# Target spans of 64 nodes instead of 128 in a graph network, and one comparison for the four one-hots of a visit

## The edit

`W = 64` takes the place of `P = 128` as the width of a visit's window: in the count of visits, in the one-hots, in the PSUM sums and in the additions to `acc`. The slabs that are loaded per visit stay 128 nodes. `build_hot` makes its four one-hots by one `tensor_tensor` over broadcast operands instead of four `tensor_scalar`; `low`, which stays 128 wide, likewise.

```diff
+W = 64
@@ setup_visits
-  tensor_scalar(end_i[:, :], end_i[:, :], 7, None, ALU.logical_shift_right)
+  tensor_scalar(end_i[:, :], end_i[:, :], 6, None, ALU.logical_shift_right)
-  scalar_tensor_tensor(out=base[:, :], in0=first[:, :], scalar=float(P), in1=base[:, :], ...)
+  scalar_tensor_tensor(out=base[:, :], in0=first[:, :], scalar=float(W), in1=base[:, :], ...)
@@ edges_gated_out; edges_relational alike
-  scalar_tensor_tensor(out=inside[:, :], in0=rel, scalar=float(1 - P), in1=rel, op0=ALU.add, op1=ALU.mult)
+  scalar_tensor_tensor(out=inside[:, :], in0=rel, scalar=float(1 - W), in1=rel, op0=ALU.add, op1=ALU.mult)
@@ edges_gated_in
-  hot = n.sb("hot", [P, R, K4, P])
+  hot = n.sb("hot", [P, R, K4, W])
-  sums = [n.ps(f"sums{b}", [P, P]) for b in range(2)]
+  sums = [n.ps(f"sums{b}", [P, W]) for b in range(2)]
-  at = acc[:, bass.ds(base, P)]
+  at = acc[:, bass.ds(base, W)]
-  for k in range(K4):
-      made = eng.tensor_scalar(low[:, t, k, :], net.iota[:, :], back[:, t, k, D:D + 1], None, ALU.is_equal)
-  made.then_inc(low_in[t], 1)
+  eng.tensor_tensor(low[:, t], bc(net.iota[:, :].unsqueeze(1), [P, K4, P]), bc(back[:, t, :, D:D + 1], [P, K4, P]),
+                    ALU.is_equal).then_inc(low_in[t], 1)
@@ build_hot
-  for k in range(K4):
-      place = net.rel[:, bass.ds(i * TV + b, 1), k:k + 1].rearrange("p v k -> p (v k)")
-      made = eng.tensor_scalar(hot[:, slot(b), k, :], net.iota[:, :], place, None, ALU.is_equal)
-  return made
+  places = net.rel[:, bass.ds(i * TV + b, 1), :].rearrange("p v k -> p (v k)")
+  mark(eng, net.marks)
+  return eng.tensor_tensor(hot[:, slot(b)], bc(net.iota[:, 0:W].unsqueeze(1), [P, K4, W]),
+                           bc(places.unsqueeze(2), [P, K4, W]), ALU.is_equal)
@@ edges_weighted; edges_gcn and edges_attention alike for hot and their PSUM sums
-  sums = [n.ps(f"sums{b}", [P, P]) for b in range(R)]
-  zs = [n.ps(f"zs{b}", [2 * H, P]) for b in range(R)]
-  out, out_z = n.sb("out", [P, R, P]), n.sb("out_z", [2 * H, R, P])
+  sums = [n.ps(f"sums{b}", [P, W]) for b in range(R)]
+  zs = [n.ps(f"zs{b}", [2 * H, W]) for b in range(R)]
+  out, out_z = n.sb("out", [P, R, W]), n.sb("out_z", [2 * H, R, W])
-  at = to[:, bass.ds(base, P)]
+  at = to[:, bass.ds(base, W)]
```

More of the change, by code:

```diff
@@ L488, in _ @@
                 steps.settle()
-                steps.done(eng.tensor_scalar(end_i[:, :], end_i[:, :], 7, None, ALU.logical_shift_right))
+                steps.done(eng.tensor_scalar(end_i[:, :], end_i[:, :], 6, None, ALU.logical_shift_right))
                 steps.settle()
@@ L519, in _ @@
                 table_steps.settle()
-                table_steps.done(eng.scalar_tensor_tensor(out=base[:, :], in0=first[:, :], scalar=float(P), in1=base[:, :],
+                table_steps.done(eng.scalar_tensor_tensor(out=base[:, :], in0=first[:, :], scalar=float(W), in1=base[:, :],
                                                           op0=ALU.mult, op1=ALU.add))
@@ L838, in _ @@
                         mark(eng, marks)
-                        eng.scalar_tensor_tensor(out=inside[:, :], in0=rel, scalar=float(1 - P), in1=rel, op0=ALU.add, op1=ALU.mult).then_inc(dve, 1)
+                        eng.scalar_tensor_tensor(out=inside[:, :], in0=rel, scalar=float(1 - W), in1=rel, op0=ALU.add, op1=ALU.mult).then_inc(dve, 1)
                         eng.tensor_copy(rows[:, s, :, D:D + 1], net.src_low[:, u4].unsqueeze(2)).then_inc(gated[s], 1)
@@ L1192, in build_hot @@
 def build_hot(net, eng, i, b, hot):
-    for k in range(K4):
-        place = net.rel[:, bass.ds(i * TV + b, 1), k:k + 1].rearrange("p v k -> p (v k)")
-        made = eng.tensor_scalar(hot[:, slot(b), k, :], net.iota[:, :], place, None, ALU.is_equal)
-    return made
+    places = net.rel[:, bass.ds(i * TV + b, 1), :].rearrange("p v k -> p (v k)")
+    mark(eng, net.marks)
+    return eng.tensor_tensor(hot[:, slot(b)], bc(net.iota[:, 0:W].unsqueeze(1), [P, K4, W]), bc(places.unsqueeze(2), [P, K4, W]), ALU.is_equal)
 def add_window(net, eng, i, b, lag, base, acc_sums, summed, sums_free, per):
@@ L1548, in edges_attention @@
         q = [n.ps(f"q{b}", [P, K4, D]) for b in range(R)]
-        both = [n.ps(f"both{b}", [P, 2, P]) for b in range(R)]
+        both = [n.ps(f"both{b}", [P, 2, W]) for b in range(R)]
         sums, zs = [t[:, 0, :] for t in both], [t[0:H, 1, :] for t in both]
@@ L2123, in meet @@
                     rel_here = net.rel[:, bass.ds(i * TV + b, 1), :].rearrange("p v k -> p (v k)")
-                    steps.done(eng.scalar_tensor_tensor(out=within[:, :], in0=rel_here, scalar=float(1 - P), in1=rel_here,
+                    steps.done(eng.scalar_tensor_tensor(out=within[:, :], in0=rel_here, scalar=float(1 - W), in1=rel_here,
                                                         op0=ALU.add, op1=ALU.mult))
```

## What the kernel has to compute

```python
x = ln(x + relu(segment_sum((x @ W)[src] * norm, dst) + b))                     # layer 0
x = ln(x + segment_sum(x[src] * e, dst) + segment_sum(x[dst] * e, src))         # layer 1
s = exp(clip(sum(K[src] * Q[dst]) / sqrt(DH), -5, 5))                           # layer 2
attn = segment_sum(V[src] * s, dst) / (segment_sum(s, dst) + 1e-6)
x = ln(x + batch-normed feed-forward of attn)
ex = exp(logits - segment_max(logits, dst)[dst])                                # layer 3
agg = segment_sum((V[src] + rel_v[type]) * ex, dst) / segment_sum(ex, dst)
x = ln(x + layer-normed feed-forward of agg)
```

## The kernel as it stood

| | |
|---|---|
| median of 3 runs | 7301.3 us |
| the profiled execution | 7301.2 us, span 7299.5 us |
| TensorE matmul busy | 4112.0 us (56%) |
| VectorE busy | 4285.7 us (59%) |
| GpSimd busy | 4574.1 us (63%) |
| ScalarE busy | 706.0 us (10%) |
| mean granted TensorE clock | 0.713 of full speed |
| one-hots `l_hot` (L1196) | 3328 comparisons, 773.8 us busy |
| one-hots `l_low` (L987) | 1040 comparisons, 242.6 us busy |

### Profiler output for the unedited kernel

How to read it: one execution, slowest core, us unless ns; L and a number is a source line. 1 busy time by engine, 2 the same in 40 slices (tenths; PEclk the granted TensorE clock), 3 DMA queues, 4 the chain that set the end, 5 groups by cost and what they waited for, 6 DMA issues and landing times. The chain is left out here.

```text
span 7299.5 us, 114768 instructions
## 1 busy us (share of the span) xinstructions
PE 4112.0 (56%) x25585; PEld 3386.4 (46%) x25585; DVE 4285.7 (59%) x12925; ACT 706.0 (10%) x1687; POOL 4574.1 (63%) x4849
## 2 busy tenths in 40 slices
PE   0187777522222236666646666676236666639956
PEld 0177667412222235555534555552135555537744
DVE  5344444443333245555556777774677787879957
ACT  0011111100000000000010000001201111121122
POOL 1477777557777767777736777770067777726621
PEclk9855555555555567777768888886678888869977
DMA  2422222245555545555525555550479999934410
GB/s 81 158 55 55 55 55 55 71 120 150 149 151 149 149 138 165 163 169 165 165 77 157 147 145 144 149 150 15 119 211 292 289 291 291 292 77 124 124 38 13
DMA packets 957138, 1015.43 MB, mean 139 GB/s; under 512 B 401741, under 2 KB 715413, under 8 KB 956493
## 3 DMA queue, kind: packets, MB, share of 16 engines
q1 hardware_dynamic: 662565, 493.81, 25.7%
q0 software_dynamic: 177456, 452.60, 20.8%
q10 hardware_dynamic: 117024, 68.06, 3.0%
HBM read 832.81 MB, written 181.12 MB: 139 GB/s over the span
## 5 line engine op out<-in xcount | busy, mean ns | idle before, releaser
L1196 DVE TENSOR_SCALAR l_hot<-iota,rel 128x128 f32<-128x128 f32 x3328 | 773.8, 301 | 795.7 <-PE l_sums L1383 606.7
L1166 POOL DMA_INDIRECT l_xs<-x,l_idx x832 | 831.2, 999 | 269.1 <-issue 239.6
L1166 POOL DMA_INDIRECT l_kvs<-kv,l_idx x832 | 818.6, 984 | 283.3 <-issue 231.0
L1166 POOL DMA_INDIRECT l_msg<-hs,l_idx x832 | 793.4, 954 | 289.0 <-issue 206.9
L815 POOL DMA_INDIRECT sorted_rows<-l_rows,l_to_i x832 | 805.7, 968 | 267.2 <-issue 224.1
L1166 POOL DMA_INDIRECT l_ks<-kvm,l_idx x832 | 788.1, 947 | 267.3 <-issue 205.0
L865 PE MATMUL l_q<-l_slab,l_pt 128*128 128x128 bf16 x2496 | 303.9, 312 | 770.4 <-DVE l_pt L761 770.4
L865 PEld LDWEIGHTS l_q<-l_slab,l_pt 128*128 128x128 bf16 x2496 | 249.0, 144 | 825.4 <-DVE l_pt L761 547.4
L2182 PE MATMUL l_q<-l_slab,l_pt 128*128 128x256 bf16 x2496 | 419.0, 311 | 362.7 <-DVE e_met L2144 360.5
L1037 PE MATMUL l_backs<-l_low,l_back 128*128 128x128 f32 x2080 | 408.3, 365 | 260.0 <-DVE l_low L987 259.6
L1383 PE MATMUL l_sums<-l_hot,l_msg 128*128 128x128 f32 x1664 | 426.0, 438 | 204.7 <-DMA l_msg<-hs,l_idx 204.6
(11 more groups left out here) (419 smaller groups left out, 8294.1 us busy)
## 6 DMA issues: line engine op xcount, KB each, us to landing
l_ea<-in_ea SPq DMA_DIRECT2D x416, 256.0 KB, 2.7
l_places<-rel_rows SPq DMA_DIRECT2D x624, 128.0 KB, 3.3
l_back<-sorted_rows SPq DMA_DIRECT2D x260, 264.0 KB
v_rows<-l_ks ACTq DMA_DIRECT2D x208, 256.0 KB
l_v<-v_rows SPq DMA_DIRECT2D x208, 256.0 KB, 2.6
l_slab<-q_parts SPq DMA_DIRECT2D x416, 96.0 KB
l_slab<-x_parts SPq DMA_DIRECT2D x208, 96.0 KB, 3.2
l_slab<-m_parts SPq DMA_DIRECT2D x208, 96.0 KB
```

The source lines that it names most:

```text
L1166: return eng.indirect_dma_start(out=out, out_offset=None, in_=table, in_offset=bass.IndirectOffsetOnAxis(ap=idx, axis=0))
L1196: made = eng.tensor_scalar(hot[:, slot(b), k, :], net.iota[:, :], place, None, ALU.is_equal)
```

## Expected

GpSimd's gathers were taken to bound three of the four one-hot passes, while TensorE would end last in the final pass. The sum was 7301 - 70 - 30 - 105, about 7095 us, between 7000 and 7190.

## Measured

Run time went up by 2.1%.

The change made the kernel slower: 7457.36 us median (7454.85 to 7466.80, 4 runs) against 7301.52 us before, a ratio of 1.0213 with a 95% interval of 1.0201 to 1.0225. The profiled execution has a span of 7465.1 us, 165.6 us more.

The account below looks back on a forecast made before the run.

Parts of the forecast that it names:

- TensorE would end last in the final pass: Last pass, `edges_weighted`: TensorE's weight loads stay, a visit takes about 1.6 instead of 2.1 us, saving about 105 us.
- The strongest way to a slower kernel: Last pass: emptier TensorE granted 0.54 of its clock, up to 4 us a visit, kernel about 7590 us; slower had 0.03.
- The 67.5 us for which GpSimd waits for TensorE: First and gated passes: narrower matmuls and earlier one-hots remove nearly all GpSimd waiting for TensorE's buffers, about 70 us.
- If the comparisons disturb GpSimd: Gather passes: gathers average 999 ns beside nine short comparisons, 947 without one-hots; part of 78 us returns, 30 counted.
- The comparisons are mostly off the path: Three one-hot passes bound by GpSimd's 832 gathers: no gather shortens, so the 774 us of comparisons mostly do not count.

## Review

### Why the prediction was wrong

The main cause of the loss is TensorE's granted clock in the last pass over the edges, `edges_weighted`. With one-hots and sums 64 columns wide it was 0.50 (1.2 GHz) instead of 1.00 (2.4 GHz), a visit took 2.87 us instead of 2.1, and the pass 593.3 instead of 437.9 us: 155 of the 165.6 us by which the span grew. These runs show it. With that pass alone put back to 128 columns the kernel took 7294 us against 7293 us before, at a clock of 1.00. With the width alone changed the kernel lost 140 us, with the same 593.3 us pass at 0.50. And with six useless matmuls added to each visit of the full change the clock rose to 1.00, and the kernel took 7432 us, where two useless matmuls had left it at 0.50 and 7617 us: more work, less time.

Point by point:

- **TensorE would end last in the final pass, at about 1.6 us a visit, which saves 105 us. This step failed.** That TensorE would be the limit was right; after the change it was busy for 592.7 of the 593 us of the pass. The 1.6 us was also about right for the 2.4 GHz level: at a clock of 1.00 the narrow visit came to 1.50 us once the six added matmuls are taken off. What failed is the assumption, in that sum, that the pass keeps the clock that it had. The term was -105 us and measured +155.
- **The strongest way to a slower kernel was said to be that TensorE, being emptier, is granted 0.54 of its clock in the last pass, as in the first.** The lower clock is what happened, and it had been put inside a 3% chance. Its price was too high: up to 4 us a visit and 7590 us, where 2.87 us and 7457 us were measured. Loads at 328 ns overlap: eight of them took 1.78 us, not 2.62. Its reason, an emptier TensorE, did not hold either, as TensorE had no idle time in the last pass after the change. What should have raised the chance was in the trace of before, in the row of the first pass (length, busy us and count of PE, PEld, DVE, ACT, POOL, then granted clock, DMA share, GB/s):

```profile
316.00:1388.00 1072.00, 827.93 (x3528) 730.27 (x3529) 427.63 (x1187) 164.96 (x415) 793.38 (x832) 0.50 0.25 66
```

  That pass sat at 0.50 (not 0.54) with TensorE busy three quarters of the time, so a well-filled TensorE was no proof of a clock of 1.00.
- **The 67.5 us for which GpSimd waits for TensorE in the first pass, and 13.7 us in the gated one, were to come back nearly whole.** This term, -70 us, failed too: nothing came back. The wait named TensorE for 23.6 and 14.0 us afterwards, and in the first pass "issue" (time in which the engine waited for nothing that the profile shows) rose from 206.9 to 251.1 us; the idle time of the group stayed at 289 us. In the trace of before, a gap of 0.30 to 0.31 us stands ahead of all but two of the 832 gathers of that pass, whichever releaser it is put down to, so the release by TensorE was last by name and cost nothing of its own.
- **If the comparisons disturb GpSimd, part of 78 us was to return, about 30.** 35 of the 78 us were "issue", 240 against 205 us in two passes whose gathers have the same idle time in all, 269 and 267 us: no loss at all. In the rest the disturbance is real, but the wrong instruction was blamed. The four short `tensor_scalar` comparisons cost little (gathers that began under one took 0.965 us against 0.950 in the first pass). What delays a gather is a `tensor_tensor` with both operands in SBUF, such as the products that were already there, and the new comparison is one more of these. A gather that it held up ended 0.82 to 0.83 us after it, so a shorter one delays less. At 512 elements it made gathers 1.28 us long where they met, and the single comparison without the narrower windows cost 111 us. At the 256 elements of the change it cost little: 1.02 us, and 10 us in the first pass. When, beside that single comparison of 512 elements, one of its operands was moved to PSUM in the gated pass, the pass fell from 1124 to 1063 us.
- **The comparisons are mostly off the path in the passes bound by gathers.** Right. These passes moved by -4 to +10 us, although VectorE has 526 us less to do and TensorE's clock fell in two of them as well (0.76 to 0.65 and 0.85 to 0.60).

On the clock, the Trainium skill, page "TensorE: Matmul & The Clock Gate", section "Part 1: The HAM clock gate", says that the throttled state is the default and "activity releases the throttle". The trace agrees in that the clock has two levels and rises when six matmuls a visit are added. The busy column alone did not tell which level was granted: TensorE was busy for all of 6640 to 6740 us at 0.50 after the change, and for 98 of the 100 us at 1.00 before it.

On the gathers, the Trainium skill, page "SBUF — State Buffer", section "Who interferes with whom", says that a VectorE instruction with two SBUF inputs contends with GpSimd instructions that read SBUF. The trace agrees: 1.280 against 0.950 us. The same section of the Trainium skill infers that `tensor_tensor` spares the making of descriptors; here the indirect DMAs, whose instruction on GpSimd reads its indices from SBUF, were delayed, and the measurement decides. No run here tells whether the reading of the indices or the making of the descriptors was held up.

It stays open what in TensorE's work decides its clock. The runs show that going from 128 to 64 columns lowered it in the last pass and that six added matmuls a visit raised it again; the first pass was at 0.50 with 128 columns too. It is also open why single passes differ by 5 to 20 us between kernels whose code for that pass is the same (the first pass took 1077, 1086, 1080 and 1088 us in four of them). No run was made of the full change with a PSUM operand in the other two gather passes, where no PSUM bank is free, nor of narrow windows in the gather passes with four comparisons each and 128 columns in the last pass.

### What to carry to other kernels

Where TensorE bounds a stretch, price a narrower matmul at both clock levels. Afterwards, compare the weight loads of the same shape with those before, since a shape that has not changed and takes 328 instead of 192 ns tells of the clock at once. Apply such a narrowing pass by pass; here the passes that are bound by gathers bore it free, and only the one bound by TensorE paid. Before several `tensor_scalar` are joined into one `tensor_tensor`, see whether GpSimd's gathers run beside it, and keep one operand in PSUM if a bank is free.

### What the runs showed of the hardware that was not expected

- TensorE with no idle time in the records was granted 0.50 for 590 us, and 748 us with two added matmuls a visit; with six added it was granted 1.00 within the first 10 us or so of the pass (0.56 in 6540 to 6550, 1.00 in 6550 to 6600).
- Added, useless matmuls made a kernel faster: 7617 us with two a visit, 7432 with six, 7457 with none.
- A gather by indirect DMA that began under a VectorE `tensor_tensor` of 128x512 with both operands in SBUF took 1.28 us on average instead of 0.95; with one operand in PSUM, 0.95. Where it was held up it ended 0.82 to 0.83 us after the VectorE instruction, with 256 and with 512 elements.
